# Preparing a layer's weights inside the edge stage of a graph-layer kernel instead of in a stage of their own

## The edit

The weight stage is gone. In the edge stage ScalarE takes a pass over each piece for the sum of its magnitudes before its first group (an activation `Abs` with `accum_out`, into `tops`), VectorE folds one pair of pieces before the first statistics and one after the normalization of each of groups 0 to 2, TensorE transposes and broadcasts the largest value ahead of its groups 2 and 3, VectorE computes the scales after group 3, and in groups 3 to 12 ScalarE writes a piece's high part and VectorE, one group later, its low part. The parts of piece n are written into the 8 KB of piece n-1 (those of piece 0 into a spare 8 KB), so `w_hi` and `w_lo` are gone and the layer stage gets eight new work buffers. The edge stage's loop over groups is unrolled. The sum over a partition's magnitudes takes the place of their maximum.

```diff
--- before.py
+++ after.py
@@ -771,15 +771,19 @@
         stored = m.sem("stored", U)
         part_t = part_dram.rearrange("(t p) d -> t p d", p=P)
 
+        w, tops, third = c.weights, m.sb("tops", [P, NPC]), m.sb("third", [P, 1])
+        top, topT, bits = m.sb("top", [P, 1]), m.sb("topT", [1, 1]), m.sb("bits", [P, 1])
+        ps_top = m.ps("ps_top", [P, P])
+        sized, folded, top_ready, top_row, topT_ready, top_all = (
+            m.sem(s) for s in ("sized", "folded", "top_ready", "top_row", "topT_ready", "top_all"))
+        max_ready, bits_ready, recip_ready, scale_ready, third_ready, w_high, w_low = (
+            m.sem(s) for s in ("max_ready", "bits_ready", "recip_ready", "scale_ready", "third_ready", "w_high", "w_low"))
+        factor = lambda n: c.scale if n == 0 else third
+
         def groups(eng, step):
 
-            for g in range(4):
+            for g in range(G):
                 step(g, g // 2, g % 2, lambda n: n < G)
-            with eng.Fori(2, G // 2 - 1) as k:
-                for h in range(2):
-                    step(k * 2 + h, k, h, lambda n: True)
-            for g in range(G - 2, G):
-                step(g, g // 2, g % 2, lambda n: isinstance(n, int) and n < G)
 
         @block.gpsimd
         def _(pool):
@@ -817,6 +821,31 @@
 
         @block.vector
         def _(dve):
+            def fold(ch):
+                one, four = w[1 + 2 * ch], w[2 + 2 * ch]
+                dve.tensor_tensor(four[:, :, :], four[:, :, :], one[:, :, :], ALU.subtract).then_inc(folded, 1)
+                dve.wait_ge(folded, 2 * ch + 1)
+                dve.scalar_tensor_tensor(one[:, :, :], one[:, :, :], 2.0, four[:, :, :], ALU.mult, ALU.add).then_inc(folded, 1)
+
+            def scales():
+                dve.wait_ge(top_all, 1)
+                dve.tensor_scalar(bits[:, :], ps_top[:, 0:1], 1e-30, None, ALU.max).then_inc(max_ready, 1)
+                dve.wait_ge(max_ready, 1)
+                dve.tensor_scalar(bits[:, :].bitcast(I32), bits[:, :].bitcast(I32), 0x7F800000, None, ALU.bitwise_and).then_inc(bits_ready, 1)
+                dve.wait_ge(bits_ready, 1)
+                dve.tensor_scalar(c.unscale[:, :], bits[:, :], 2.0 ** -23, None, ALU.mult)
+                dve.reciprocal(c.scale[:, :], bits[:, :]).then_inc(recip_ready, 1)
+                dve.wait_ge(recip_ready, 1)
+                dve.tensor_scalar(c.scale[:, :], c.scale[:, :], 2.0 ** 13, None, ALU.mult).then_inc(scale_ready, 1)
+                dve.wait_ge(scale_ready, 1)
+                dve.tensor_scalar(third[:, :], c.scale[:, :], 1.0 / 6.0, None, ALU.mult).then_inc(third_ready, 1)
+
+            def weights_low(n):
+                hi, lo = split_piece(c, n)
+                dve.wait_ge(w_high, n + 1)
+                dve.wait_ge(w_low, n)
+                dve.scalar_tensor_tensor(lo, w[n][:, :, :], factor(n)[:, :], hi, ALU.mult, ALU.subtract).then_inc(w_low, 1)
+
             def statistics(g, k, h):
                 dve.wait_ge(gathered[h], 16 * U * (k + 1))
                 for b in range(U):
@@ -838,15 +867,36 @@
                 for b in range(U):
                     dve.tensor_scalar(normal[b][:, :], got[h][b][:, :], mv[h][:, b, 0:1], rstd[h][:, b:b + 1],
                                       ALU.subtract, ALU.mult).then_inc(normal_ready, 1)
+                if g < 3:
+                    dve.wait_ge(sized, 2 * g + 5)
+                    fold(g + 1)
+                if g == 1:
+                    dve.wait_ge(sized, NPC)
+                    dve.tensor_reduce(top[:, :], tops[:, :], AX.X, ALU.max).then_inc(top_ready, 1)
+                if g == 2:
+                    dve.wait_ge(top_row, 1)
+                    dve.tensor_reduce(topT[:, :], ps_top[0:1, 0:P], AX.X, ALU.max).then_inc(topT_ready, 1)
+                if g == 3:
+                    scales()
+                if 4 <= g < 4 + NPC:
+                    weights_low(g - 4)
                 if ok(g + 1):
                     statistics(g + 1, k + h, 1 - h)
 
+            dve.wait_ge(sized, 3)
+            fold(0)
             statistics(0, 0, 0)
             groups(dve, step)
 
         @block.tensor
         def _(pe):
             def step(g, k, h, ok):
+                if g == 2:
+                    pe.wait_ge(top_ready, 1)
+                    pe.transpose(ps_top[0:1, 0:P], top[:, :], c.ident[:, :]).then_inc(top_row, 1)
+                if g == 3:
+                    pe.wait_ge(topT_ready, 1)
+                    pe.matmul(ps_top[:, 0:1], c.ones[0:1, :], topT[:, :], start=True, stop=True).then_inc(top_all, 1)
                 for b in range(U):
                     pe.wait_ge(weight_ready, g * U + b + 1)
                     pe.wait_ge(normal_ready, g * U + b + 1)
@@ -862,7 +912,19 @@
                     act.wait_ge(summed, g * U + b + 1)
                     act.wait_ge(stored[b], 16 * g)
                     act.copy(part[b][:, :], ps[b][:, :]).then_inc(copied, 1)
-
+                if 3 <= g < 3 + NPC:
+                    n = g - 3
+                    hi, _ = split_piece(c, n)
+                    act.wait_ge(third_ready, 1)
+                    act.wait_ge(folded, 2 * CH)
+                    act.wait_ge(w_low, n)
+                    act.activation(hi, w[n][:, :, :], ACT.Copy, scale=factor(n)[:, :]).then_inc(w_high, 1)
+
+            for n in range(NPC):
+                act.wait_ge(c.weights_loaded[n], 16)
+                act.wait_ge(sized, n)
+                act.activation(c.spare[:, 0:2, :].bitcast(BF16).rearrange("p a (b d) -> p (a b) d", d=D), w[n][:, :, :], ACT.Abs,
+                               accum_out=tops[:, n:n + 1]).then_inc(sized, 1)
             groups(act, step)
 
         @block.sync
@@ -965,80 +1027,14 @@
         sp.dma_start(c.weights[n][:, :, :], pieces[n][0]).then_inc(c.weights_loaded[n], 16)
 
 
-def weight_phase(nc, m, c, base_w, spline_w):
...
-def target(c, ch, g):
-
-    if g is None:
-        return c.w_hi[:, :, NB, :], c.w_lo[:, :, NB, :]
-    return c.w_hi[:, ch, 4 * g:4 * g + 4, :], c.w_lo[:, ch, 4 * g:4 * g + 4, :]
+def split_piece(c, n):
+
+    room = c.spare if n == 0 else c.weights[n - 1]
+    return [room[:, 2 * part:2 * part + 2, :].bitcast(F16).rearrange("p a (b d) -> p (a b) d", d=D) for part in range(2)]
+
+
+def split_rows(c, part, ch, f):
+    return split_piece(c, 0)[part][:, ch, :] if f == NB else split_piece(c, 1 + 2 * ch + f // 4)[part][:, f % 4, :]
 
 
 def layer_phase(nc, m, c, x, part_dram, slot_dram, meta_dram, out):
@@ -1054,10 +1050,10 @@
 
         halves = lambda w: [w[:, 0:2, :], w[:, 2:4, :]]
         quarters = lambda w: [w[:, n, :] for n in range(4)]
-        y, a, b1, a2, b2 = (halves(w) for w in c.weights[0:5])
-        both = [*halves(c.weights[5]), *halves(c.weights[6])]
-        agg, xt = quarters(c.weights[7])[0:2], quarters(c.weights[7])[2:4]
-        out0, (th, zz) = quarters(c.weights[8])[0:2], quarters(c.weights[8])[2:4]
+        y, a, b1, a2, b2 = (halves(w) for w in c.work[0:5])
+        both = [*halves(c.work[5]), *halves(c.work[6])]
+        agg, xt = quarters(c.work[7])[0:2], quarters(c.work[7])[2:4]
+        out0, (th, zz) = quarters(c.work[8])[0:2], quarters(c.work[8])[2:4]
         side = pair("side", [P, 2, D], F16)
         h2 = pair("h2", [P, D])
         parts = [v[:, 1, :].bitcast(F16) for v in both]
@@ -1201,8 +1197,8 @@
                 for f in fs:
                     for ch in range(CH):
                         cols = slice(ch * P, (ch + 1) * P)
-                        for part, (lhs, rhs) in enumerate(((f_hi, c.w_hi), (f_hi, c.w_lo), (f_lo, c.w_hi))):
-                            mm = pe.matmul(ps_out[b][:, :], lhs[b][:, f, cols], rhs[:, ch, f, :],
+                        for part, (lhs, rhs) in enumerate(((f_hi, 0), (f_hi, 1), (f_lo, 0))):
+                            mm = pe.matmul(ps_out[b][:, :], lhs[b][:, f, cols], split_rows(c, rhs, ch, f),
                                            start=first and f == fs[0] and ch == 0 and part == 0,
                                            stop=last and f == fs[-1] and ch == CH - 1 and part == 2)
                 mm.then_inc(f_used, 1)
@@ -1724,19 +1720,18 @@
         c.weights_loaded, c.experts_loaded = m.sem("weights_loaded", NPC), m.sem("experts_loaded", 3)
         with ExitStack() as whole:
 
-            memory = lambda numbers: [whole.enter_context(nc.sbuf_tensor(f"weights{n}", [P, 4, D], F32)) for n in numbers]
-            c.weights = memory(range(EARLY))
+            memory = lambda name, numbers: [whole.enter_context(nc.sbuf_tensor(f"{name}{n}", [P, 4, D], F32)) for n in numbers]
+            c.weights = memory("weights", range(EARLY))
             sort_phase(nc, m, c, row, col, base_w, spline_w, slot_dram, meta_dram)
-            c.weights += memory(range(EARLY, NPC))
+            c.weights += memory("weights", range(EARLY, NPC))
+            c.spare = memory("spare", range(1))[0]
             with ExitStack() as ectx:
                 c.rowb = ectx.enter_context(nc.sbuf_tensor("rowb", [P, ET, P], F32))
```

(6 more changed lines are left out.)

## The program it belongs to

```python
        agg = jax.ops.segment_sum(att[:, None] * h[col], row, num_segments=N_NODES)
        grid = _grid()
        basis = _b_splines(agg, grid)
        out = jax.nn.silu(agg) @ base_w.T + jnp.einsum('nip,oip->no', basis, spline_w)
        return out
...
    x = x + _L0_gnn_ref(_layernorm(x, axis=-1), L0_gnn_W, L0_gnn_a, L0_gnn_base_w, L0_gnn_spline_w, edge_index)
    x = x + _L0_ffn_ref(_layernorm(x, axis=-1)[None], L0_ffn_switch_w, L0_ffn_switch_b, L0_ffn_expert_w, L0_ffn_expert_b)[0]
```

## Baseline

| | |
|---|---|
| median of 3 runs | 2985.6 us (2984.48 to 2996.13) |
| the profiled execution's own time | 2990.51 us |
| its span | 2988.6 us |
| TensorE busy, share of the span | 2673.5 us, 89% |
| VectorE busy | 2296.1 us, 77% |
| ScalarE busy | 1456.2 us, 49% |
| GpSimd busy | 857.1 us, 29% |
| granted TensorE clock, mean | 0.922 of full speed |

### One profiled run, no edit

The page is one execution under the profiler, slowest core; times in us unless marked ns, Lnnn a source line. Parts: engine busy times, 40 slices in busy tenths (PEclk is TensorE's granted clock), DMA queues, the critical chain, the costliest instruction groups (busy, mean ns, idle before and its releaser), DMA issues. The chain is left out here.

```text
span 2988.6 us, 46094 instructions
## 1 busy us (share of the span) xinstructions
PE 2673.5 (89%) x12914; PEld 1388.4 (46%) x12914; DVE 2296.1 (77%) x5020; ACT 1456.2 (49%) x2374; POOL 857.1 (29%) x1066
## 2 busy tenths in 40 slices
PE   8689656419999999999999999999999999959997
PEld 7667322104444444444444444444444444423443
DVE  7899778677777777777777777777777777727886
ACT  4425523156555555555555566666666666501110
POOL 5500088201222222222222222222222222214444
PEclk6579877659999999999999999999999999979999
DMA  5698488400111111111111111111111111039997
GB/s 180 208 363 330 173 279 295 144 25 15 53 51 51 53 53 53 53 53 50 52 52 50 48 48 49 44 44 41 41 41 41 41 40 38 33 110 292 278 292 205
DMA packets 227049, 325.64 MB, mean 109 GB/s; under 512 B 125899, under 2 KB 126321, under 8 KB 225584
## 3 DMA queue, kind: packets, MB, share of 16 engines
q1 hardware_dynamic: 191088, 233.94, 24.6%
q0 software_dynamic: 35904, 91.03, 9.2%
HBM read 158.19 MB, written 164.01 MB: 108 GB/s over the span
## 5 line engine op out<-in xcount | busy, mean ns | idle before, releaser
L1205 PE MATMUL l_ps_out<-w_hi,l_f_lo 128*128 128x512 f16 x2844 | 1078.8, 379 | 0.0
L1205 PE MATMUL l_ps_out<-w_hi,l_f_hi 128*128 128x512 f16 x2844 | 1078.8, 379 | 0.0
L1205 PE MATMUL l_ps_out<-w_lo,l_f_hi 128*128 128x512 f16 x2844 | 1078.8, 379 | 0.0
L1256 ACT ACTIVATE weights<-l_ps_agg,g_mid 128x512 f32<-128x512 f32 x316 | 200.7, 692 | 532.8 <-PE l_ps_agg L1197 532.8
L1205 PEld LDWEIGHTS l_ps_out<-w_hi,l_f_lo 128*128 128x128 f16 x2844 | 278.4, 98 | 336.3 <-issue 1.1
L1205 PEld LDWEIGHTS l_ps_out<-w_lo,l_f_hi 128*128 128x128 f16 x2844 | 278.3, 98 | 310.6 <-issue 1.1
L1205 PEld LDWEIGHTS l_ps_out<-w_hi,l_f_hi 128*128 128x128 f16 x2844 | 278.5, 98 | 308.8 <-issue 1.1
L1164 POOL TENSOR_SCALAR l_ve<-l_mv 128x1 f32<-128x1 f32 x79 | 34.9, 442 | 1193.8 <-DVE l_mv L1441 1193.8
L1282 ACT CAST l_f_hi<-weights 128x1024 f16<-128x1024 f32 x158 | 166.7, 1055 | 254.7 <-DVE weights L1337 254.7
L1590 PE MATMUL x_ps_y<-x_w_hi,x_hT 128*128 128x512 f16 x768 | 238.8, 383 | 25.1 <-issue 10.7
L1413 DVE SCALAR_TENSOR_TENSOR l_f_lo<-weights,l_f_hi 128x512 f16<-128x512 f32 x79 | 54.7, 692 | 203.7 <-ACT l_f_hi L1309 203.7
(11 more groups left out here) (293 smaller groups left out, 4320.2 us busy)
## 6 DMA issues: line engine op xcount, KB each, us to landing
slot_dram<-s_cleared SPq DMA_DIRECT2D x8, 6144.0 KB, 36.2
part_dram<-e_part SPq DMA_DIRECT2D x98, 256.0 KB, 5.3
x_x<-slot_dram SPq DMA_DIRECT2D x96, 256.0 KB, 3.9
n_x<-in_x SPq DMA_DIRECT2D x80, 256.0 KB, 3.6
weights<-in_x SPq DMA_DIRECT2D x79, 256.0 KB, 2.6
out<-weights SPq DMA_DIRECT2D x79, 256.0 KB, 2.0
g_expert_w<-in_expert_w SPq DMA_DIRECT2D x16, 1024.0 KB, 7.2
weights<-in_spline_w SPq DMA_DIRECT2D x8, 1024.0 KB, 25.2
```

The costliest lines, as they stand in the source:

```text
L1205: mm = pe.matmul(ps_out[b][:, :], lhs[b][:, f, cols], rhs[:, ch, f, :], start=first and f == fs[0] and ch == 0 and part == 0, stop=last an ...
L1256: done = act.activation(y[g][:, j, :], flat(ps_agg[b]), ACT.Abs, bias=c.mid[:, 2 * g + j:2 * g + j + 1], scale=20.0)
```

## Expected

The prediction took GpSimd to set the edge stage's 12.40 us period, with VectorE's rstd wait as room. Removing 64.5 us and repaying 12 saves 52.5, from 2985.6 to 2933 us, range 2922 to 2951.

## Measured

The edit saved 1.1% of the run time.

The kernel after takes 2957.8 us (median of 4 runs, 2952.28 to 2958.14) against 2989.2 us for the kernel before, measured together with it: a ratio of 0.9887 with a 95% interval of 0.9867 to 0.9906. That is 31 us faster; 52.5 us were predicted, and 2957.8 lies above the predicted range of 2922 to 2951. The profiled execution has a span of 2950.5 us.

The account below looks back on a forecast made before the run.

Parts of the forecast that it names:

- Removing the weight stage frees its whole 64.5 us: Between carry and layer stage: only the weight stage runs there, so 64.5 us of pure path leave; layer products take as long.
- ScalarE's passes, the reductions moved to it and the unrolling are free: Edge stage: ScalarE's nine absolute passes, nine high parts and the moved reductions should be free; unrolling should move nothing.
- that wait is the room: Edge stage, nine groups: VectorE's rstd wait absorbs a 2.34 us low part except at most 0.5 us each, 4.5 in all.
- A pair of folds overruns the room by 2.8 us in three groups: Edge stage, three groups: a 4.58 us pair of folds exceeds VectorE's rstd wait by about 2.8 us each, 8.4 in all.
- The first pair of folds is free: Edge stage's start: one pair of folds falls into VectorE's 16.09 us wait for the first gathers and costs nothing.
- About 12 us repaid in all: Edge stage: overruns of 8.4 us by folds and at most 4.5 by low parts, with small operations, give back 12 us.
- The strongest way to the other side: Edge stage: VectorE's added passes double beside gathers, none hidden; 83 us return for 64.5, near 3004 us; slower given 0.03.
- The time foreseen for passes that hide nothing: Edge stage: VectorE's added passes keep their length but none of them hides, giving about 2962 us.

## Review

### Why the prediction was wrong

**The main cause.** The kernel became 31 us faster (2989.2 to 2957.8 us, ratio 0.9887, interval 0.9867 to 0.9906) and not 52.5 us as predicted (2933 us, range 2922 to 2951): removing the weight stage freed 64.5 us, but the edge stage grew from 197.2 to 228.4 us. Sixteen of VectorE's seventeen passes, with both inputs in SBUF, each held up a gather that GpSimd was issuing (3.1 us under a low part, 2.0 to 3.05 us under a fold, instead of 0.95), and GpSimd is what sets the period of the edge stage: in the groups with a low part it goes on without a wait while VectorE waits 2.51 us for the reciprocal roots (`rstd`) that GpSimd computes. The last pass met no gather. With the second input of all seventeen passes in PSUM instead, at the same number, length and place of the passes, the 98 gathers took 97.2 us again instead of 127.5 and the edge stage 207.9 us. Of the 31.2 us, 20.6 are therefore the blocking of GpSimd and 10.6 are what the passes cost without it, by one profiled execution of each kernel.

- *Removing the weight stage frees its whole 64.5 us.* Right. The layer stage starts right behind the carry stage, and its products take as long as before (1977.7 us from first to last, against 1978.7).
- *ScalarE's passes, the reductions moved to it and the unrolling are free.* Right. With VectorE's passes left out and all of these kept, the edge stage took 196.2 us, against 197.2 before the change.
- *VectorE waits 1.75 to 1.85 us for rstd in each period of 12.40 us; that wait is the room, and a low part of 2.34 us overruns it by at most 0.5 us.* This step failed. The prediction knew that GpSimd sets the period, but took GpSimd's own time as unchanged: what the passes cost GpSimd stood at nothing, without a reason. VectorE's wait was there, but GpSimd had none, and the pass slowed GpSimd itself. A group with a low part and gathers took 14.66 us, 2.2 us longer and not 0.5, while VectorE's wait for rstd grew to 2.51 us. With the low pass's second input in PSUM the period was 12.55 us, so for VectorE's chain alone the bound of 0.5 us held: 0.15 was measured (at a wait of 1.75 us the sum itself gives 0.6). The eight groups grew by 17.8 us together; the reckoning had at most 4.
- *A pair of folds overruns the room by 2.8 us in three groups.* Nearly right in size, 3.3 us each, but by luck: GpSimd set the time here too. Two gathers in each of these groups lost 3.2 us together, and VectorE still waited 1.0 to 1.3 us for rstd. Without the blocking VectorE's chain does set the time, 14.8 to 15.0 us, 2.4 to 2.6 above 12.4.
- *The first pair of folds is free, because VectorE waits 16 us there.* Wrong by about 2 us, for the same cause: two gathers in its shadow took 2.45 and 2.03 us instead of 0.95, and the first normalization came 24.5 us after the stage's beginning, against 22.5 before the change and 22.1 with the folds' second input in PSUM.
- *About 12 us repaid in all.* The sum for VectorE's chain came near, 10.6 us measured without the blocking, though not term by term: the three groups with folds took 7.4 for 8.4, the nine low parts 2.9 for at most 4.5, half of that in the last group alone. The term that was missing, 20.6 us, is larger than all that were in it.
- *The strongest way to the other side was that VectorE's passes take twice as long beside the gathers.* They took 2.29 and 2.35 us, as in the weight stage. The engine that lost the time was GpSimd. The time foreseen for passes that hide nothing, 2962 us, is close to the measured one, but not by that way: VectorE had idle time left, and the same load cost 10.6 us once its inputs lay elsewhere.

The Trainium skill, page "SBUF — State Buffer", section "Who interferes with whom", states that a VectorE instruction with two SBUF inputs contends with a GpSimd instruction that reads SBUF, since its second input comes through the read interface that the two share. The trace agrees: the gathers, whose row numbers lie in SBUF, took 3.11 us under such a pass and 0.95 us when the pass had its second input in PSUM.

### What to carry to other kernels

Before work is moved into another engine's idle time, look at which engine sets the period there, and ask what the moved work does to that engine; the idle time of the engine that takes the work is not enough. Here, where GpSimd issues gathers back to back, a VectorE pass with two inputs in SBUF was paid for almost whole (2.2 us of 2.35), although VectorE waited 2.5 us in each of these groups; the same pass with one input in PSUM cost 0.1 to 0.2 us, and ScalarE's passes cost nothing. In a trace the sign is an engine whose busy time grows with the same instructions (98 gathers, 97.3 to 127.5 us) while the engine that was given the work waits longer for it in each group (2.51 us instead of 1.75 to 1.85).

### What the runs showed of the hardware

- TENSOR_TENSOR and SCALAR_TENSOR_TENSOR on 128x2048 fp32, both inputs in SBUF, both hold up an indirect gather: 3.04 and 3.11 us instead of 0.95. The gather ends 0.8 us after the pass that it began under, so nearly all of its own time is still to come then; VectorE's pass loses nothing (2.29 and 2.35 us, against 2.29 and 2.34 where no gather ran).
- The Trainium skill, page "SBUF — State Buffer", section "Who interferes with whom", tells of a probe in which `tensor_tensor` did not stall a DMA, and infers as the reason that generating descriptors needs the write interface. Here a gather under a TENSOR_TENSOR took 3.04 us, so for an indirect gather the measurement decides otherwise. Which of the gather's accesses waits is not shown by any run.
- Statistics with one input in SBUF held up nothing: gathers beside them took 0.95 us, as did those beside a pass of 2.34 us with its second input in PSUM. The normalizations, with one 128x512 input in SBUF and two scalars per partition, may slow GpSimd: seven index copies took 1.55 to 1.56 us beside them and 0.89 while VectorE stood idle, before the change as well as after. No run changes the normalizations, so this cause is not shown.
